# One-column products for norms and gates, and another order of first phase, fold and tail, in an adaptive-layernorm transformer layer

**Profiler page.** The page is one execution under the profiler, slowest core; times in us unless marked ns, Lnnn a source line. Parts: engine busy times, 40 slices in busy tenths (PEclk is TensorE's granted clock), DMA queues, the critical chain, the costliest instruction groups (busy, mean ns, idle before and its releaser), DMA issues.

```text
span 2407.3 us, 43330 instructions; the slowest of 8 cores (2393.0 to 2407.3 us)
## 1 busy us (share of the span) xinstructions
PE 2289.0 (95%) x16852; PEld 1283.9 (53%) x16852; DVE 691.0 (29%) x1210; ACT 1367.2 (57%) x1413; POOL 319.6 (13%) x317
## 2 busy tenths in 40 slices
PE   2799999999999999999999998899999999999999
PEld 1345666666665666666656664344444444444444
DVE  2752222222221222212255665831212021111101
ACT  1644999999988999999977773203030212212030
POOL 1321000000000000000035444520101010100100
PEclk8899999999999999999999999999999999999999
DMA  9614123134329000003275678651202020211101
GB/s 178 233 36 71 28 41 42 32 57 63 58 32 122 11 6 10 10 6 62 76 222 174 171 193 227 193 174 36 67 22 88 18 70 19 69 35 53 53 18 44
DMA packets 165430, 187.91 MB, mean 78 GB/s; under 512 B 104608, under 2 KB 129260, under 8 KB 164720
## 3 DMA queue, kind: packets, MB, share of 16 engines
q1 hardware_dynamic: 146640, 148.97, 21.4%
q0 software_dynamic: 18448, 35.65, 10.9%
q10 hardware_dynamic: 144, 0.52, 0.1%
HBM read 153.66 MB, written 67.12 MB: 92 GB/s over the span
## 4 chain that ended last, share of the span: by engine, by line
PE 87%; DVE 4%; issue 3%; DMA 3%; ACT 2%; POOL 1%; SPq 1%; DVEq 0%; ACTq 0%; POOLq 0%
PE bk L502 45%; PE sc L502 41%; DMA wm<-wmod 2%; ACT expT L754 1%; DMA aoT<-ao_scr 1%; DVE bst L981 1%; DVE bst L982 1%; DVE Wo_sb L866 0%; DMA xr<-x 0%; PE sc L524 0%; DVE tmp L866 0%; ACT hT L754 0%; SPq L1353 0%; POOL rsC L1252 0%; DVE h2F L863 0%
## 5 line engine op out<-in xcount | busy, mean ns | idle before, releaser
L754 ACT ACTIVATE expT<-sc,Bneg 128x1024 bf16<-128x1024 f32 x1024 | 1109.1, 1115 | 146.2 <-PE sc L502 137.0
L502 PEld LDWEIGHTS bk<-v_aug,expT 128*128 128x128 bf16 x8192 | 543.0, 98 | 239.1 <-issue 30.9
L502 PE MATMUL bk<-v_aug,expT 128*128 128x129 bf16 x8192 | 630.7, 221 | 13.6 <-DVE ao_ch L858 8.7
L502 PE MATMUL sc<-qS,kS 128*128 128x512 bf16 x2048 | 611.2, 380 | 12.1 <-ACT expT L754 7.6
L754 ACT ACTIVATE g<-sc,vecT 128x512 bf16<-128x512 f32 x256 | 176.5, 689 | 703.0 <-PE sc L502 703.0
L502 PE MATMUL sc<-h2F,w_sb 128*128 128x512 bf16 x2048 | 446.6, 379 | 0.0
L502 PE MATMUL bk<-w2q,g 128*128 128x512 bf16 x1536 | 334.1, 379 | 0.0
L502 PEld LDWEIGHTS sc<-h2F,w_sb 128*128 128x128 bf16 x2048 | 200.5, 98 | 242.1 <-issue 0.8
L502 PE MATMUL bk<-hT,Wre 128*128 128x512 bf16 x768 | 284.0, 380 | 1.3 <-DVE tg L1058 0.8
L502 PEld LDWEIGHTS bk<-w2q,g 128*128 128x128 bf16 x1536 | 150.2, 98 | 181.3
L502 PEld LDWEIGHTS sc<-qS,kS 128*128 128x128 bf16 x2048 | 174.9, 98 | 102.8 <-issue 33.2
(11 more groups left out here) (117 smaller groups left out, 1222.3 us busy)
## 6 DMA issues: line engine op xcount, KB each, us to landing
xr<-x SPq DMA_DIRECT2D x32, 512.0 KB, 6.7
xo<-x SPq DMA_DIRECT2D x32, 512.0 KB, 4.4
x_scr<-xo SPq DMA_DIRECT2D x32, 512.0 KB, 4.5
x1f<-x_scr SPq DMA_DIRECT2D x32, 512.0 KB, 4.0
out<-x1f SPq DMA_DIRECT2D x32, 512.0 KB, 2.9
wms<-wmod POOLq DMA_DIRECT2D x8, 1024.0 KB, 12.6
ao_scr<-ao_ch SPq DMA_DIRECT2D x32, 256.0 KB, 3.1
w1b<-w POOLq DMA_DIRECT2D x8, 1024.0 KB, 20.5
```

What stands on the lines that cost most here:

```text
L502: return tensor.matmul(out, lhsT, rhs, start=start, stop=stop, skip_group_check=True)
L754: return scalar.activation(out, in_, fn, bias=bias, scale=scale)
```

**Old kernel.**

| what | value |
|---|---|
| median of 3 runs | 2413.58 us |
| profiled execution, its own time | 2408.82 us |
| its span, slowest core (core 7) | 2407.3 us |
| spans of the eight cores | 2393.0 to 2407.3 us |
| TensorE busy | 2289.0 us (95%) |
| ScalarE, VectorE, GpSimd busy | 1367.2, 691.0, 319.6 us |
| chain that ended last | TensorE 87%, VectorE 4%, issue 3%, DMA 3%, ScalarE 2% |

**Computes.**

```python
# x: (8, 4096, 1024), c: (8, 1024); 8 heads of 128; LAMBDA_INIT 0.8
sa, ca, ga, sb, cb, gb = (silu(c) @ wmod).reshape(8, 6, 1, 1024)  # by index
ga = (2*(ga >= 0) - 1) * max(abs(ga), 0.25); gb likewise
h = layernorm(x) * (1 + ca) + sa
q, k, v = h @ Wq + bq, h @ Wk + bk, h @ Wv + bv
attn = softmax(q @ k.T / sqrt(128))
attn_out = attn @ v1 - lam * (attn @ v2)     # v1, v2: heads 0-3, 4-7 of v
attn_out = 0.2 * (layernorm(attn_out) * ln_w + ln_b)
x = x + ga * (attn_out @ Wo + bo)
h = layernorm(x) * (1 + cb) + sb
x = x + gb * (gelu(h @ w1 + b1) @ w2 + b2)
```

**Patch.** Squared norms: instead of `ones.T @ squares` (512 columns streamed, 64 equal rows of result), each 128x128 block of squares is the stationary operand and a column of ones is streamed, so that a column of the bank holds the norms of 128 rows. The maxima over columns are taken by VectorE, then turned by a product with the identity, and their maximum is taken over the row. The gates (modulation columns 4 to 7) use the weight blocks as stationary operand, as the shifts already did. In the first phase the norms of a chunk come after the next chunk's first projection, the waits for the transposed chunk go by slice, and ScalarE and GpSimd take the reciprocal deviation of a later chunk after the second head's outputs. Wo's fold includes the gate (GpSimd multiplies, VectorE finishes), so that the tile eviction is one VectorE instruction. In the tail, transposed attention rows have three buffers, one load stands ahead of w2's, the up-projections are placed otherwise, and the first block's down-projection goes in parts of the contraction.

```diff
 def mod2_use(j):
-    if j < 4:
-        atoms = [[("mod2", j, i, k4 + k) for k in range(4)] for i in range(4) for k4 in (0, 4)]
-        return use(atoms, load + [("mod2_out", j)])
-    return use([[("mod2", j, 0, kt)] for kt in range(KT)], load + [("mod2_out", j)])
+    atoms = [[("mod2", j, i, kt) for i in (i2, i2 + 1) for kt in range(KT)] for i2 in (0, 2)]
+    return use(atoms, load + [("mod2_out", j)])
...
+    n = 3 if t >= NT - 10 else 2
...
-              [("wo_out", t, 1)] + more(2, ("ao_load", t + 2)) + [("x1_store", t)]
+              [("wo_out", t, 1)] + more(n, ("aoT_load", t + n), ("aoR_load", t + n))
+              + [("x1_store", t)]
...
-            fill.give(fold_uses(), 2 * TILE_IT - 8)
+            fill.give(fold_uses(), 2 * TILE_IT - 30)
...
-    steps += [("w2_load", 0), ("w2_load", 1)]
+    steps += [("aoT_load", NT - 8), ("aoR_load", NT - 8), ("w2_load", 0), ("w2_load", 1)]
     for t in tiles:
+        if t == NT - 8:
+            steps += [("up", 0, n) for n in range(mt, mt + 4)]
+            mt += 4
...
-            steps.append(("up", 0, mt))
-            mt += 1
+            n_up = 1 if t >= NT - 8 else 2
+            steps += [("up", 0, n) for n in range(mt, mt + n_up)]
+            mt += n_up
...
# TensorE, first phase
-                    mm(bank(6 + h)[64 * w:64 * w + 64, :], ones64[:, :], sqA[2 * h + w][:, :],
-                       True, True).then_inc(p_nm1, 1)
+                    for i in range(4):
+                        col = NT * w + 4 * c + i
+                        ins = mm(bank(6 + h)[:, col:col + 1], sqA[2 * h + w][:, i * 128:(i + 1) * 128],
+                                 ones64[:, 0:1], True, True)
+                    ins.then_inc(p_nm1, 1)
+        def bound_t(h, b):
+            return mm(bank(b)[0:2, 128:256], nk2[h % 2][:, 0:2], ident_b[:, :], True, True)
...
-                wait_hT(pe, c)
                 for kt in range(KT):
+                    wait_hT(pe, c, kt)
...
         for c in range(NC):
+            qk_first(c, 0)
             if c >= 1:
                 norms(c - 1)
-            qk_first(c, 0)
...
# TensorE, down-projection
+            parts = ((0, 16), (16, 24), (24, MT)) if b == 0 else ((0, MT),)
+            for four in range(2):
+                for k0, k1 in parts:
+                    for i4 in range(4):
...
# TensorE, filler
-                    i = mm(bank(7)[64 * w:64 * w + 64, :], ones64[:, :], sqF[w][:, :], True, True)
+                    for i in range(4):
+                        ins = mm(bank(7)[:, 4 * w + i:4 * w + i + 1],
+                                 sqF[w][:, i * 128:(i + 1) * 128], ones64[:, 0:1], True, True)
...
-                    ins = mm(bank(7), silu_r[:, kt * 128:(kt + 1) * 128],
-                             wms[:, kt * 512:(kt + 1) * 512], kt == 0, kt == KT - 1)
+                ins = mm(bank(7)[:, i:i + 1], wms[:, kt * 512 + i * 128:kt * 512 + (i + 1) * 128],
+                         silu_T[:, kt:kt + 1], kt == 0, kt == KT - 1)
...
# ScalarE, first phase
+            qk_out(c, 1)
             if c + 2 < NC:
                 rstd(c + 2)
-            qk_out(c, 1)
...
# VectorE
-                vector.reduce_max(nmx[h % 2][:, c:c + 1], bank(7), axis=AXX).then_inc(v_use, 1)
+                vector.tensor_copy(
+                    nall[h % 2][:, :].rearrange("p (w n) -> p w n", w=2)[:, :, 4 * c:4 * c + 4],
+                    bank(7)[:, 0:8].rearrange("p (w i) -> p w i", w=2)).then_inc(v_use, 1)
...
-                    ins = stt(w, w, vecT[:, C_LNW + kt:C_LNW + kt + 1], bank(7), ALU.mult,
-                              ALU.subtract)
-                    if kt == KT - 1:
-                        ins.then_inc(v_use, 1)
+                    if kt == 0:
+                        ve.wait_ge(v_ga, ch + 1)
+                        tt(mg[:, :], bank(7), ga_b[:, cs], ALU.mult).then_inc(v_use, 1)
+                        ve.wait_ge(*emptied(key))
+                    ve.wait_ge(g_wf, KT * ch + kt + 1)
+                    stt(w, wf[kt % 2][:, :], vecT[:, C_LNW + kt:C_LNW + kt + 1], mg[:, :],
+                        ALU.mult, ALU.subtract).then_inc(v_wo, 1)
...
-                stt(tmp[ch][:, :], bank(uses[key][1]), rsB[t % 4][:, 0:1], ga_b[:, cs], ALU.mult,
-                    ALU.mult).then_inc(v_use, 1)
-                if ch == 1:
-                    ve.wait_ge(*emptied(key))
-                    ve.wait_ge(g_xg, t + 1)
-                    tt(xo[t % 3][:, cs], xo[t % 3][:, cs], tmp[ch][:, :], ALU.add).then_inc(v_x1, 1)
+                ve.wait_ge(g_xg, t + 1)
+                stt(xo[t % 3][:, cs], bank(uses[key][1]), rsB[t % 4][:, 0:1], xo[t % 3][:, cs],
+                    ALU.mult, ALU.add).then_inc(v_use, 1)
...
# GpSimd
             squares(c, 0)
+            squares(c, 1)
             if c + 2 < NC:
                 rstd(c + 2)
-            squares(c, 1)
...
+                gpsimd.tensor_tensor(wf[kt % 2][:, :], Wo_sb[:, kt * H + ch * 512:kt * H + (ch + 1) * 512],
+                                     ga_b[:, ch * 512:(ch + 1) * 512], ALU.mult).then_inc(g_wf, 1)
```

More of the change, by code:

```diff
@@ L88, in bound_uses @@
 def bound_uses(h):
-    yield use([[("bound_b", h)]], [], [])
+    yield use([[("bound_t", h)]], [("bound_t_out", h)])
+    yield use([[("bound_b", h)]], [])
 def mod2_use(j):
     load = [("mod2_load", j + 1)] if j < 7 else []
-    if j < 4:
-        atoms = [[("mod2", j, i, k4 + k) for k in range(4)] for i in range(4) for k4 in (0, 4)]
-        return use(atoms, load + [("mod2_out", j)])
-    return use([[("mod2", j, 0, kt)] for kt in range(KT)], load + [("mod2_out", j)])
+    atoms = [[("mod2", j, i, kt) for i in (i2, i2 + 1) for kt in range(KT)] for i2 in (0, 2)]
+    return use(atoms, load + [("mod2_out", j)])
 def head_uses(h):
@@ L132 @@
 AT = {0: [("mod2_load", 0)], 24 * NT: [("wo_load",)],
-      26 * NT + 2: [("ao_load", 0), ("ao_load", 1), ("x_load", 0), ("x_load", 1), ("xg", 0)],
+      26 * NT + 2: [("aoR_load", 0), ("aoT_load", 0), ("aoR_load", 1), ("aoT_load", 1),
+                   ("x_load", 0), ("x_load", 1), ("xg", 0)],
       TILE_IT - 2: [("ao_stats", 0)],
@@ L238, in stages @@
     return steps
-USE_OF = {"proj": 4, "norm": 3, "bound_b": 2, "mod2": 2, "wo_fold": 3, "wo": 3}
+USE_OF = {"proj": 4, "norm": 3, "bound_t": 2, "bound_b": 2, "mod2": 2, "wo_fold": 3, "wo": 3}
 def bank_uses(steps):
@@ L321, in build_nc @@
     wms = at("wms", KT * 512, BF16, STG)
-    silu_r = at("silu_r", KT * 128, BF16, STG + 8192)
-    tg = [at("tg%d" % i, 512, F32, STG + 10240 + 2048 * i) for i in range(2)]
     ln_r = [at("ln_r%d" % i, KT * 128, BF16, STG + 8192 + 2048 * i) for i in range(2)]
@@ L327, in build_nc @@
     xo = [at("xo%d" % i, H, F32, RW + 16384 + 4096 * i) for i in range(3)]
-    tmp = [at("tmp%d" % i, 512, F32, RW + 28672 + 2048 * i) for i in range(2)]
+    wf = [at("wf%d" % i, 512, F32, RW + 28672 + 2048 * i) for i in range(2)]
+    mg = at("mg", 512, F32, RW + 16384 + 8192)
     aoR = [at("aoR%d" % i, H, BF16, SL[2] + 2048 * i) for i in range(2)]
-    aoT = [at("aoT%d" % i, H, BF16, SL[2] + 4096 + 2048 * i) for i in range(2)]
+    aoT = [at("aoT%d" % i, H, BF16, o) for i, o in enumerate((SL[2] + 4096, SL[2] + 6144, SQ))]
     h2 = [at("h2_%d" % i, H, BF16, STG + 8192 + 2048 * i) for i in range(3)]
@@ L359, in build_nc @@
     rec8 = const("rec8", 8, F32)
-    nmx = [const("nmx%d" % i, NC, F32) for i in range(2)]
+    tg = [const("tg%d" % i, 4, F32) for i in range(2)]
+    nall = [const("nall%d" % i, 2 * NT, F32) for i in range(2)]
+    nk2 = [const("nk2_%d" % i, 2, BF16) for i in range(2)]
     bnd = [const("bnd%d" % i, 4, F32) for i in range(2)]
@@ L398, in build_nc @@
     d_xs = [sem("d_xs%d" % i) for i in range(3)]
-    d_at = [sem("d_at%d" % i) for i in range(2)]
+    d_at = [sem("d_at%d" % i) for i in range(3)]
     d_h2 = [sem("d_h2_%d" % i) for i in range(3)]
@@ L414, in build_nc @@
     p_T, v_hT, a_hT = sem("p_T"), sem("v_hT"), sem("a_hT")
-    p_qk1, a_qk1, g_sq1, p_nm1, v_nm1 = (sem(n) for n in ("p_qk1", "a_qk1", "g_sq1", "p_nm1", "v_nm1"))
+    p_qk1, a_qk1, g_sq1, p_nm1 = (sem(n) for n in ("p_qk1", "a_qk1", "g_sq1", "p_nm1"))
+    v_nk, p_bt = sem("v_nk"), sem("p_bt")
     v_wvc, p_v, v_v, g_ones = sem("v_wvc"), sem("p_v"), sem("v_v"), sem("g_ones")
@@ L421, in build_nc @@
     p_use, v_use, a_use = sem("p_use"), sem("v_use"), sem("a_use")
-    v_sq, v_silu, v_tg, v_gate, v_lnr, v_gab, v_ga = (
-        sem(n) for n in ("v_sq", "v_silu", "v_tg", "v_gate", "v_lnr", "v_gab", "v_ga"))
+    v_sq, v_tg, v_gate, v_lnr, v_gab, v_ga = (
+        sem(n) for n in ("v_sq", "v_tg", "v_gate", "v_lnr", "v_gab", "v_ga"))
     v_aos, v_mB, g_rB = sem("v_aos"), sem("v_mB"), sem("g_rB")
     v_x1s, v_mC, g_rC, g_rt = sem("v_x1s"), sem("v_mC"), sem("g_rC"), sem("g_rt")
-    g_xg, g_x1, v_x1, v_h2 = (sem(n) for n in ("g_xg", "g_x1", "v_x1", "v_h2"))
+    g_xg, v_h2 = sem("g_xg"), sem("v_h2")
+    g_wf, v_wo = sem("g_wf"), sem("v_wo")
     v_hm, g_gbb, g_xb, p_u, a_u, p_y, v_y, v_f = (
@@ L443, in wait_x1, with wait_hT @@
```

(167 more changed lines are left out.)

5 lines of the change are left out of this document (removed).

**Predicted.** TensorE was taken to bound the kernel, busy for 2289 of 2407 us. Gains of 13 (products), 15 (tail), 5 (squares), 2 (fold) and 2 (evictions) summed to 37 us: 2377 us, range 2360 to 2396.

**Outcome.** Run time went up by 0.79%.

The changed kernel is slower: its time is 1.0079 times that of before (95% interval 1.0063 to 1.0095), some 19 us more; it took 2422.55 to 2442.64 us beside 2411.23 to 2414.12 us. These and all later times leave out the executions, some of every kernel, that a lower clock on one die or both made some per cent longer. The profiled execution has a span of 2421.6 us on its slowest core (core 1); the eight cores take 2404.6 to 2421.6 us.

The account below looks back on a forecast made before the run.

Parts of the forecast that it names:

- Products in the attention: Attention heads with projections: one-column norm products save 9.6 us, gate products 3 us; with the first phase's 3.7, 13 of 16 counted.
- Tail: Tail: nearly all of the 15.8 us wait for transposed attention rows goes, and a little lost clock returns: 15 us.
- First phase: First phase: half of the 9.7 us waits for squares goes, 5 us; its norm products separately get 3.7 us cheaper.
- Fold: Wo's fold: its 4.5 us of waits go in part, as VectorE waits for GpSimd at each of sixteen steps: 2 us.
- strongest way to the other side: Second fold and ramp: VectorE, held by GpSimd, evicts late at a segment border; later normalisation delays the ramp: 2420 us.
- Lighter tile evictions: Tile evictions: made lighter, they give 1 to 2 us.

**Why the prediction was wrong.**

Forecast were 2377 us (2360 to 2396) and a gain of 37 us; measured was a loss of some 19 us. The main cause is a term that the sum did not have: the store of the gates.

**The missing term.** The prediction counted the gates as cheaper products and called what follows them on VectorE off the path. It passed over that a column-shaped result no longer leaves as one row: each of the four stores is 512 pieces of 4 bytes, plain in the diff as a rearranged, non-contiguous destination. Nobody waits soon for these stores, which is why they seemed free. But in the 25 us behind the first of them the DMA engines move 36 GB/s where they moved 137 before, and TensorE stands for 9.94 us, with ScalarE behind it. With the store alone put back to one row (which holds a constant in place of the gates) the changed kernel took 2384.97 us, 0.9861 of before, and heads 2 and 3 took 303.0 us in place of 354.1; with the store alone cut into pieces the kernel before took 2448.67 to 2457.29 us beside 2417.18 to 2421.04.

What TensorE lacked in its stops was its instructions: all 29 stops of over 3 us in the attention of heads 0 to 5 that the profile puts down to "issue" (no wait that it shows) end 0.5 to 1.6 us after a 16 KB packet on the DMA queue that it calls "instruction", whether the store has landed by then or not. How the store keeps these packets back isn't shown.

The Trainium skill, page "DMA: Bandwidth & Descriptors", section "Rules for kernel authors", says that a non-contiguous last dimension lowers to one descriptor per element. The trace agrees: the changed kernel has 167537 packets in place of 165430, 2107 more, and four stores of 512 pieces in place of one make 2044. The Trainium skill, page "Runtime: NRT & Kernel Launch", section "Instruction fetch mechanics", says that an engine's sequencer fetches its instructions over a DMA queue of its own and that this is mostly hidden. The trace agrees on the queue; hidden it was not here, where TensorE stood for up to 17.5 us.

**Products in the attention: at most 12.6 us forecast, 20 us measured.** The prediction added 9.6 us for norms and 3 for gates here to 3.7 in the first phase, and counted 13 of the 16. With the gates stored as one row, the three pairs of heads gain 303.1 - 298.3, 314.2 - 303.0 and 295.8 - 292.8, together 19 us, and by the whole stage up to the fold's first product the medians fall from 926.9 to 906.5 us. Heads 4 and 5, where only norms changed, gain 3.0 to 3.2 us, a third of the 9.6 forecast for all norms: the price of 0.03 us for a one-column product was right, and nothing had to be taken off for ScalarE. The remainder falls where gates and modulation are computed. Which of their waits gave it was not tested.

**Tail: 15 us forecast, 18.5 measured**, from 112.2 to 93.7 us between the last exponential and the first down-projection. TensorE waits for no transposed attention rows any more, where it had waited 15.8 us, as was said; the clock that was to come back did too (core 7: 0.95 granted in this stretch before, 1.00 after). No run parts the load put ahead of the weights from the third buffer and the other placement of the up-projections.

**First phase: 5 us for the squares, and up to 3.7 us for its products, forecast; 3.4 in all measured.** The 9.7 us of waits for squares are gone, but what the later normalisation hands back to the transposes was under-sized. TensorE's wait for normalised rows between 64 and 213 us was 5.8 us, once; after the change it is

```profile
PE sc L536 <- ACT h_bf L780: 15.2, 4, 9.1
```

The timeline of the ramp (core 1) shows the chain that the new order makes: GpSimd first squares, then negates the mean, ScalarE normalises only then, and the transposes wait for that. No run undoes this order, so this reading is of the trace alone.

```profile
74.84 1.04 POOL L1208 TENSOR_TENSOR sqA<-qS 128x512 bf16<-128x512 bf16 x1 [0.69 <-ACT qS L780]
...
75.83 0.70 POOL L1195 TENSOR_TENSOR nmA<-mvA,rsA 128x4 f32<-128x4 f32 x1
...
77.37 2.37 ACT L780 ACTIVATE h_bf<-xr,nmA,rsA 128x1024 bf16<-128x1024 f32 x2 [1.88 <-POOL nmA L1198]
...
79.88 1.95 PE L536 MATMUL sc<-ident_b,h_bf 128*128 128x128 bf16 x32 [2.14 <-ACT h_bf L780]
```

**Fold: 2 us of gain forecast, 4.2 us of loss measured.** This is the danger that the prediction named as its strongest way to the other side, at the size of a few us. VectorE finishes Wo's second half in step with GpSimd, across the border of a segment; the evictions (here `ao_ch`, behind `rec`) come late, TensorE waits 7.56 us for the bank, and ScalarE stands for 8.66 us (timeline of core 1 after the change):

```profile
1225.67 2.65 POOL L1266 TENSOR_TENSOR wf<-Wo_sb,ga_b 128x512 f32<-128x512 bf16 x2 [0.69 <-DVE Wo_sb L892]
1227.31 2.23 DVE L892 SCALAR_TENSOR_TENSOR Wo_sb<-wf,vecT,mg 128x512 bf16<-128x512 f32 x2 [1.12 <-POOL wf L1266]
1229.46 0.17 DVE L1034 RECIPROCAL rec<-bk 128x3 f32<-128x3 f32 x1
...
1230.50 1.99 PE L514 MATMUL bk<-v_aug,expT 128*128 128x129 bf16 x16 [7.56 <-DVE ao_ch L884]
...
1233.50 1.11 ACT L780 ACTIVATE expT<-sc,Bneg 128x1024 bf16<-128x1024 f32 x1 [8.66 <-PE sc L514]
```

With the gates stored as one row and the fold's end 14 half-iterations earlier this stretch took 71.3 us on all cores, in place of 75.6 or more.

**Lighter tile evictions: 1 to 2 us forecast, not made out.** Iterations 832 to 1024 took 262.0 us before and 261.0 after, but from core to core 261.9 to 263.5 and 259.0 to 263.6.

Taken together, the terms that the sum did have come out near the forecast: 0.9861 without the pieces, where 2377 / 2413.58 = 0.9849 was forecast. In part that is luck, for the misses cancel: products in the attention and tail gave some 7 and 3.5 us more than forecast, first phase and fold some 5 and 6 us less.

What stays open is the size of the store's cost: on heads 2 and 3 it was 26 us in the kernel before with its stores cut and 51 in the changed one, with the same four stores, though they landed later in the former (37.3 to 83.8 us for the first three, against 14.9 to 28.1). In the changed kernel cores 1, 4 and 7 lose more than 10 us at the fourth store too, on core 1 because VectorE can't overwrite a buffer whose earlier store to DRAM hasn't landed (10.8 us for TensorE); no run parts this from the rest.

**What to carry to other kernels.**

When a change turns a result from a row into a column, follow the result to the end of its way: a store that no engine waits for stopped TensorE here for up to 17.5 us at a time, because instructions come over the DMA engines as loads and stores do and came late behind it. Before costing products, look in a diff for destinations that become non-contiguous and count their pieces. A result of 128 by 4 that leaves in four contiguous values from each partition cost 5 us here at most, where single elements cost 51. And read the end of an unexplained stop against all DMA queues, on more than one core: on core 1 alone the store's own landing looked like what released TensorE.

**What the runs showed of the hardware.**

A store of only 2 KB in 512 pieces took 14.9 to 28.1 us to land in the changed kernel, and 14.5 to 83.8 us in the kernel before with its gate stores cut. In the changed kernel, core 1, the load of modulation weights beside the first such store took 30.2 us, against 13.2 with the gates stored as one row, and the attention store behind it 43.4 us, against 24.5. TensorE went on for 16 us after that store was issued and then stood for 9.94 us; the granted clock over those 25 us was 0.86, and the stretch 570 to 595 us still had 0.94. On the queue read as TensorE's, instructions came in packets of 16 KB, one every 12.5 us on average in the attention of heads 0 to 5 of the changed kernel, and every stop of over 3 us put down to issue ended 0.5 to 1.6 us after one. One-column products on 128x128 stationary blocks followed one another densely enough to lose no clock: the granted clock of the stage of attention with projections is 1.00 with one row stored, and 0.98 with the pieces.
